# Sharing two of twenty score squares with VectorE and GpSimd in an eight-core attention kernel

### What does this kernel compute?

```python
def taylor_feature_map(x):                     # x: 16 features of a head
    x2 = x[..., :, None] * x[..., None, :]
    off, diag = x2[..., IU, JU], jnp.square(x)
    return jnp.concatenate([ones, x / RRD, diag / (RD * R2), off / RD], axis=-1)
q, k = taylor_feature_map(heads(h @ Wq.T)), taylor_feature_map(heads(h @ Wk.T))
kv = jnp.cumsum(k[..., None, :] * v[..., :, None], axis=2)
y = jnp.einsum('bhtD,bhtdD->bhtd', q, kv)
denom = jnp.sum(q * jnp.cumsum(k, axis=2), axis=-1, keepdims=True) + EPS
x = layernorm(x + merge_heads(y / denom) @ Wo.T)
```

### Which lines change?

In the 12 groups without a norm, blocks 10 and 15 are no longer squared by ScalarE. VectorE copies their scores from PSUM to the ring buffer, which frees the slot, and GpSimd squares them in place; VectorE's mask then waits for GpSimd. In these groups the projection also comes after block 7 instead of 9, and TensorE and VectorE go through their steps in another order. The groups with a norm keep the old order. (Where a step does nothing in a group of a kind, such as `divide` in one with a norm, it is left out.)

```diff
--- before.py
+++ after.py
@@ -214,7 +214,7 @@
         parts_out, rows_in = ([sem(f"{n}{k}") for k in range(2)] for n in ("parts_out", "rows_in"))
         ones_set = sem("ones_set")
         x_scanned, before_done = sem("x_scanned"), sem("before_done")
-        scores_ready, squared, probs_ready = (sem(n) for n in ("scores_ready", "squared", "probs_ready"))
+        scores_ready, squared, copied, pool_squared, probs_ready = (sem(n) for n in ("scores_ready", "squared", "copied", "pool_squared", "probs_ready"))
         probs_used, sums_read = ([sem(f"{n}{a}") for a in range(HALVES)] for n in ("probs_used", "sums_read"))
         weight_done, strips_done = sem("weight_done"), sem("strips_done")
         y_moved, last_moved = [sem(f"y_moved{n}") for n in range(2)], sem("last_moved")
@@ -232,7 +232,10 @@
         N_GROUPS = NB * GROUPS
         n_heads_of = lambda m: HPG if BLOCKS[m][2] == ALL else HPG // 2
 
-        squared_to = lambda g, m: N_BLOCKS * g + m + 1
+        NORM_GROUP = GROUPS - 1
+        SHARED = lambda g: () if g % GROUPS == NORM_GROUP else (10, 15)
+        shared_to = lambda g, m: sum(len(SHARED(n)) for n in range(g)) + sum(n in SHARED(g) for n in range(m + 1))
+        squared_to = lambda g, m: N_BLOCKS * g + m + 1 - shared_to(g, m)
         MASKED = [m for m, (i, a, _) in enumerate(BLOCKS) if a == tile(i) * P // BANK]
         masked_to = lambda g, m: len(MASKED) * g + sum(n <= m for n in MASKED)
 
@@ -249,14 +252,13 @@
         N_PARTS = 2 * UNITS
         PROJECTIONS = [("parts", 0), ("parts", 1), ("values", 0), ("values", 1), ("parts", 2), ("parts", 3), ("values", 2), ("values", 3),
                        ("before", 0)]
-        NORM_GROUP = GROUPS - 1
-        PARTS_AT, OUT_AT, TURN_AT = 9, 1, 18
+        PARTS_AT, OUT_AT, TURN_AT = lambda g: 9 if g % GROUPS == NORM_GROUP else 7, 1, 18
 
 
 
         def jobs_after(g, m):
             b, gi = divmod(g, GROUPS)
-            if m == PARTS_AT and b + 1 < NB:
+            if m == PARTS_AT(g) and b + 1 < NB:
                 yield ("parts", N_PARTS * (b + 1) + gi)
             if gi == NORM_GROUP and b >= 1 and m in (OUT_AT, TURN_AT):
                 yield ("out" if m == OUT_AT else "turn", b - 1)
@@ -268,6 +270,12 @@
         place_of = {user: n for n, user in enumerate(USERS)}
         slot_of = lambda *user: slots[place_of[user] % len(slots)]
 
+        def wait_squared(engine, g, m):
+            if m in SHARED(g):
+                engine.wait_ge(pool_squared, shared_to(g, m))
+            else:
+                engine.wait_ge(squared, squared_to(g, m))
+
         def slot_free(pe, *user):
 
             n = place_of[user] - len(slots)
@@ -275,7 +283,11 @@
                 return
             kind, which = USERS[n]
             if kind == "block":
-                pe.wait_ge(squared, squared_to(*divmod(which, N_BLOCKS)))
+                at_g, m = divmod(which, N_BLOCKS)
+                if m in SHARED(at_g):
+                    pe.wait_ge(copied, shared_to(at_g, m))
+                else:
+                    pe.wait_ge(squared, squared_to(at_g, m))
             elif kind == "parts":
                 pe.wait_ge(split, which + 1)
             else:
@@ -443,7 +455,9 @@
                 if last in MASKED:
                     pe.wait_ge(probs_ready, masked_to(g, last))
                 else:
-                    pe.wait_ge(squared, squared_to(g, last))
+                    for m in range(last + 1):
+                        if BLOCKS[m][0:2] == (i, a) and (m == last or (m in SHARED(g)) != (last in SHARED(g))):
+                            wait_squared(pe, g, m)
                 from_, to = from_of(i, a), halves[a].stop
                 for h in range(HPG):
                     mm = nc.tensor.matmul(sums[STRIP * h:STRIP * h + STRIP, from_:to], v_strips[:, j, HPG * gi + h, :],
@@ -452,6 +466,40 @@
                 mm.then_inc(probs_used[a], 1)
 
             def group(g):
+                at(g, score, 0)
+                at(g - 1, add_step, 5, 1)
+                at(g, score, 1)
+                at(g, score, 2)
+                at(g, score, 3)
+                at(g - 1, add_step, 6, 1)
+                at(g - 1, add_step, 6, 0)
+                at(g, score, 4)
+                at(g, score, 5)
+                at(g - 1, add_step, 7, 1)
+                at(g, score, 6)
+                at(g, score, 7)
+                at(g, score, 8)
+                at(g, score, 9)
+                at(g, add_step, 0, 1)
+                at(g, add_step, 0, 0)
+                at(g, score, 10)
+                at(g, score, 11)
+                at(g, score, 12)
+                at(g, add_step, 1, 1)
+                at(g, add_step, 2, 1)
+                at(g, score, 13)
+                at(g, score, 14)
+                at(g, add_step, 2, 0)
+                at(g, score, 15)
+                at(g, score, 16)
+                at(g, add_step, 3, 1)
+                at(g, score, 17)
+                at(g, add_step, 4, 0)
+                at(g, score, 18)
+                at(g, score, 19)
+                at(g, add_step, 4, 1)
+
+            def norm_group(g):
                 at(g, score, 0)
                 at(g - 1, add_step, 5, 1)
                 at(g - 1, add_step, 6, 0)
@@ -486,7 +534,10 @@
                 at(g, add_step, 4, 1)
 
             for g in range(N_GROUPS + 1):
-                group(g)
+                if g % GROUPS == NORM_GROUP:
+                    norm_group(g)
+                else:
+                    group(g)
 
         @block.scalar
         def _(act):
@@ -512,7 +563,8 @@
 
             for g in range(N_GROUPS):
                 for m in range(N_BLOCKS):
-                    square(g, m)
+                    if m not in SHARED(g):
+                        square(g, m)
                     for kind, which in jobs_after(g, m):
                         if kind == "parts":
                             act.wait_ge(projected, len(PROJECTIONS) + which - N_PARTS + 1)
@@ -612,15 +664,20 @@
                 dve.wait_ge(weight_done, done + 1)
                 nc.vector.tensor_tensor(tile_n(num), tile_n(num), weight[:, :], ALU.mult).then_inc(weight_done, 1)
 
+            def copy_scores(g, m):
+                dve.wait_ge(scores_ready, N_BLOCKS * g + m + 1)
+                buffer_free(dve, g, BLOCKS[m][0])
+                nc.vector.tensor_copy(probs_of(m), scores_of(g, m)).then_inc(copied, 1)
+
             def mask(g, m):
 
-                dve.wait_ge(squared, squared_to(g, m))
+                wait_squared(dve, g, m)
                 diag = probs_of(m)[:, :, 0:P]
                 nc.vector.scalar_tensor_tensor(diag, diag, 1.0, causal[:, None, :].to_broadcast([P, n_heads_of(m), P]), ALU.add,
                                                ALU.mult).then_inc(probs_ready, 1)
 
             def split_low(g):
-                for kind, which in jobs_after(g, PARTS_AT):
+                for kind, which in jobs_after(g, PARTS_AT(g)):
                     low(which, slot_of(kind, which))
 
             def own_step(g):
@@ -646,6 +703,31 @@
                     normalise_rows(nc, dve, rec, b, rows_of, rows_of, here).then_inc(rec["x1_done"], 1)
 
             def group(g):
+                at(g - 1, mask, 19)
+                at(g, mask, 0)
+                at(g, mask, 1)
+                at(g, divide, 0)
+                at(g - 1, sums_out, 1)
+                at(g - 1, sums_out, 0)
+                at(g, divide, 1)
+                at(g, mask, 4)
+                at(g, split_low)
+                at(g, mask, 5)
+                at(g, mask, 6)
+                at(g, copy_scores, 10)
+                at(g, own_step)
+                at(g, mask, 9)
+                at(g, mask, 10)
+                at(g, copy_scores, 15)
+                at(g, mask, 13)
+                at(g, divide, 2)
+                at(g, mask, 14)
+                at(g, mask, 15)
+                at(g, divide, 3)
+                at(g, mask, 18)
+                at(g - 1, next_values)
+
+            def norm_group(g):
                 at(g - 1, sums_out, 0)
                 at(g, norm_step, "sum")
                 at(g - 1, mask, 19)
@@ -657,23 +739,21 @@
                 at(g, mask, 6)
                 at(g - 1, sums_out, 1)
                 at(g, norm_step, "moments")
-                at(g, divide, 0)
-                at(g, own_step)
                 at(g, mask, 9)
                 at(g, split_low)
                 at(g, mask, 10)
                 at(g - 1, next_values)
                 at(g, norm_step, "normalise")
                 at(g, mask, 13)
-                at(g, divide, 1)
                 at(g, mask, 14)
-                at(g, divide, 2)
                 at(g, mask, 15)
                 at(g, mask, 18)
-                at(g, divide, 3)
 
             for g in range(N_GROUPS + 1):
-                group(g)
+                if g % GROUPS == NORM_GROUP:
+                    norm_group(g)
+                else:
+                    group(g)
 
         @block.gpsimd
         def _(pool):
```

(9 more changed lines are left out.)

### Where does the old version spend its time?

The page is one execution under the profiler, slowest core; times in us unless marked ns, Lnnn a source line. Parts: engine busy times, 40 slices in busy tenths (PEclk is TensorE's granted clock), DMA queues, the critical chain, the costliest instruction groups (busy, mean ns, idle before and its releaser), DMA issues. The chain is left out here.

```text
span 597.7 us, 10526 instructions; the slowest of 8 cores (583.2 to 597.7 us)
## 1 busy us (share of the span) xinstructions
PE 522.1 (87%) x3496; PEld 281.0 (47%) x3496; DVE 391.4 (65%) x985; ACT 449.1 (75%) x743; POOL 138.4 (23%) x175
## 2 busy tenths in 40 slices
PE   2956999999999999999999999974799899895865
PEld 1622333333343333343334334442678788774654
DVE  1511444455768546775466659975799999988466
ACT  1444999999989999989999932452589888884545
POOL 8000000000001000010000101923566566555234
PEclk9957999999999999999999989985799999997679
DMA  7899987758776788778771146000000000000000
GB/s 181 213 138 235 197 177 158 150 125 184 167 161 135 127 174 188 166 98 179 115 156 26 20 99 196 2 0 1 1 1 2 1 2 2 2 2 0 0 2 18
DMA packets 22263, 56.75 MB, mean 95 GB/s; under 512 B 6209, under 2 KB 8642, under 8 KB 21954
## 3 DMA queue, kind: packets, MB, share of 16 engines
q1 hardware_dynamic: 22178, 56.03, 45.5%
q10 hardware_dynamic: 32, 0.07, 0.1%
HBM read 34.84 MB, written 17.04 MB: 87 GB/s over the span
## 5 line engine op out<-in xcount | busy, mean ns | idle before, releaser
L511 ACT ACTIVATE att_probs<-att_slot 128x1024 f32<-128x1024 f32 (+2 forms) x320 | 269.2, 997 | 22.3 <-PE att_slot L419 16.0
L619 DVE SCALAR_TENSOR_TENSOR att_probs<-att_probs,att_causal 128x256 f32<-128x256 f32 x192 | 96.3, 512 | 109.7 <-ACT att_probs L511 108.3
L449 PE MATMUL att_sums<-att_probs,att_v_strips 128*32 128x512 f32 (+3 forms) x1536 | 158.8, 502 | 0.9 <-issue 0.6
L419 PE MATMUL att_slot<-att_q_rows,att_k_rows 49*128 49x512 f32 (+3 forms) x768 | 130.7, 409 | 15.3 <-DMA att_k_rows<-parts 7.9
L419 PEld LDWEIGHTS att_slot<-att_q_rows,att_k_rows 49*128 49x128 f32 x768 | 63.6, 189 | 140.4 <-ACT att_probs L511 108.4
L120 POOL TENSOR_TENSOR rec_rstd<-rec_var_eps,rec_neg_half 128x8 f32<-128x8 f32 (+1 forms) x6 | 9.9, 1644 | 362.5 <-DVE rec_var_eps L113 362.5
L449 PEld LDWEIGHTS att_sums<-att_probs,att_v_strips 128*32 128x32 f32 x1536 | 33.8, 108 | 50.5 <-issue 42.3
L496 ACT ACTIVATE att_hi<-att_slot 128x1024 fp32r<-128x1024 f32 x16 | 16.4, 1025 | 26.3 <-PE att_slot L375 17.3
L1285 PE MATMUL mix_ring<-mix_c_xk,mix_from_ck 128*128 128x256 f32 x112 | 29.7, 411 | 6.6 <-DVE mix_c_xk L1594 6.6
L532 DVE SCALAR_TENSOR_TENSOR att_lo<-att_slot,att_hi 128x1024 fp32r<-128x1024 f32 x16 | 19.6, 1225 | 19.7 <-ACT att_hi L496 19.7
L593 DVE TENSOR_TENSOR y_strips<-att_sums,att_before 128x512 f32<-128x512 f32 x32 | 22.0, 686 | 11.2 <-PE att_sums L449 11.2
(11 more groups left out here) (238 smaller groups left out, 861.3 us busy)
## 6 DMA issues: line engine op xcount, KB each, us to landing
att_q_rows<-parts SPq DMA_DIRECT2D x96, 128.0 KB, 4.1
att_k_rows<-parts SPq DMA_DIRECT2D x96, 128.0 KB, 6.7
parts<-att_hi SPq DMA_DIRECT2D x16, 512.0 KB, 3.3
parts<-att_lo SPq DMA_DIRECT2D x16, 512.0 KB, 4.0
den<-in_xT SPq DMA_DIRECT2D x4, 512.0 KB, 9.9
rec_x_in_tok<-in_x SPq DMA_DIRECT2D x4, 512.0 KB, 5.9
num<-y_strips SPq DMA_DIRECT2D x63, 32.0 KB
den<-y_strips SPq DMA_DIRECT2D x63, 32.0 KB
```

The costliest lines, as they stand in the source:

```text
L419: mm = nc.tensor.matmul(slot[:, to:to + queries.stop - queries.start], k_rows[gi % 2][rows, h, keys], q_rows[gi % 2][rows, h, queries], st ...
L449: mm = nc.tensor.matmul(sums[STRIP * h:STRIP * h + STRIP, from_:to], v_strips[:, j, HPG * gi + h, :], probs[i % RING][:, h, from_ - lo_:to ...
L511: nc.scalar.activation(probs_of(m), scores_of(g, m), ACT.Square).then_inc(squared, 1)
L619: nc.vector.scalar_tensor_tensor(diag, diag, 1.0, causal[:, None, :].to_broadcast([P, n_heads_of(m), P]), ALU.add, ALU.mult).then_inc(prob ...
```

### How fast was the old version?

| | |
|---|---|
| time, median of the runs | 599.67 us |
| the profiled execution's own time | 599.56 us |
| span of the slowest core in it (core 3) | 597.7 us |
| spans of the eight cores | 583.2 to 597.7 us |
| busy share of the span, PE / DVE / ACT / POOL | 87% / 65% / 75% / 23% |
| instructions on PE / DVE / ACT / POOL | 3496 / 985 / 743 / 175 |

### Faster or slower?

Faster: a run takes 0.55% less time than it did.

The changed kernel took 596.18 us beside 598.67 us for the kernel before (medians of 20 executions each). The ratio is 0.9945, with a 95% interval of 0.9927 to 0.9962: 3.3 us faster. Both medians include some executions in which a die ran at a lower granted clock and took longer; the ratios leave these out. A second comparison, among the experiments, gave 0.9911 (0.988 to 0.9942). The forecast was 589.5 us, 10 us faster.

What follows compares the result with a forecast made beforehand. The prediction took ScalarE to pace the attention, with TensorE taking over near 17 us a group; 0.85 us a plain group, 10 us in all, gave 589.5 us, 8 times in 10 between 581 and 599.

Steps and rivals of the forecast that it cites:

- That ScalarE paces the plain groups and that taking two squares off it helps: Attention: ScalarE, busy 19.24 to 20.00 of 20 us, is the pacer or close; two squares fewer give at most 17 us.
- The 1.44 us a group: Plain groups: estimated ScalarE time for one 1024 and one 512 square, 0.91 and 0.53 us; 17 us over 12 groups.
- That TensorE stops the gain near 17 us: Groups with a projection: TensorE's adds, projection and score blocks, about 17 us, become the pacer before all is gained.
- That all 12 plain groups gain the same, 10 us in all: Attention: each plain group gains 0.85 us, 10 us in all, below the 17 us ceiling.
- VectorE's fixed order: Plain groups: VectorE copies block 10 late or waits for GpSimd, TensorE stalls, 1 us more each: 612 us; slower 0.07.
- That groups without a projection gain as much: Plain groups without a projection: the same 0.85 us was expected as for every plain group.
- That a core's gain is the time's gain: Whole kernel: the 10 us from the plain groups was taken in full off the kernel's time, giving 589.5 us.

### Why was the prediction half right?

The prediction took 0.85 us off each of the 12 plain groups, those without a norm, and so 10 us off the kernel; 3.3 us were measured. The gain there is comes mainly from the squares shared: with them 17.64 us instead of 18.31 us in an ordinary group with a projection. What was missing has three parts, told below: a core gained 6.8 us and not 10 up to the attention's last add, mainly because a mask of VectorE collides with GpSimd's new square (1.9 us); 0.6 us of that is given back behind the add; and the slowest core, whose time counts, gained less than the mean core.

**That ScalarE paces the plain groups and that taking two squares off it helps: right.** The order of the changed kernel with all 20 squares on ScalarE takes 18.31 us in a group with a projection, with the two shared 17.64 us. The 1.44 us a group that it estimated to come off ScalarE were too much as the profile counts it: the squares' busy time fell from 269.2 to 257.9 us, 0.94 us in each of the 12 groups.

**That TensorE stops the gain near 17 us: right.** With all ScalarE squares of the plain groups after the first and all copies cut to one column, a group with a projection takes 17.28 us, and TensorE is busy for all of it. So of 18.51 us at most 18.51 - 17.28 = 1.23 us could be had. The working names two adds, a projection and the score blocks, 2 x 1.06 + 1.98 + 20 x 0.35 = 11.1 us; its 17 us needs the group's other ten adds, which it doesn't name. The forecast of 0.85 us a plain group was met in six groups: 18.51 to 17.64 us, or 0.87 us. That it fits so well is in part luck: 0.85 us isn't worked out from the terms, and 0.20 of the 0.87 us came from the new order, for which the prediction has no term.

**That all 12 plain groups gain the same, 10 us in all: wrong. This is the step that failed.** The term measured 6.8 us over groups 1 to 15 of a core (281.5 to 274.7 us, from one group's first score to the next one's). Beside the six groups with 0.87 us, group 4 gained 0.56, the two without a projection and without a step of their own (13 and 14) 0.46 each, group 8 lost 0.1 and group 12 lost 1.1 us: these five gained 0.3 us between them. In group 0, which starts under a halved clock and varies by some 10 us from core to core, no gain can be read. Unforeseen, the four groups that end a batch gained 1.25 us together from the order around them. Of this 0.6 us is given back at once: the new order leaves VectorE both halves of the last sums to read after the last add, which takes it 1.29 us instead of 0.69 us, and the next stage starts that much later.

**The main cause of the shortfall on a core: a mask of VectorE that collides with GpSimd's new square.** In groups 8 and 12 VectorE has one more step, which collects a core's own sequence (0.74 and 1.28 us), placed between the copy of block 10 and the mask of block 9. It delays the mask into GpSimd's square of block 10, and the mask then takes 2.38 us instead of 0.68 us, ending 0.5 us after the square; in group 12 TensorE idles 1.16 us for it and ScalarE 1.20 us in turn. Moving that one step to the end of the group took group 8 from 18.53 to 17.87 us and group 12 from 17.61 to 16.39 us: 1.9 us of the 3.2 us that were missing on a core. That GpSimd's square is what holds the mask is shown by a run in which the square was cut to one column and the step left in its place: two masks then took 1.29 us together, and the two groups 17.86 and 16.39 us. The Trainium skill, GPSIMD Engine Reference, Specifications, states that GpSimd's SBUF interfaces are shared with VectorE, with contention for instructions with two SBUF inputs. The trace agrees: the mask has two SBUF inputs. The division's reciprocal, with one, took its usual 0.94 us beside a square.

The prediction had named VectorE's fixed order as the way in which the time could grow, but at the copy; the copy came in time, and the price was paid at the mask behind it. With copies and GpSimd's squares of one column the ordinary plain groups stayed at 17.64 and 16.18 us, so there the hand-off of 3.5 us (VectorE's copy and GpSimd's square of block 10) costs nothing.

**That groups without a projection gain as much: wrong size.** They had the most to gain, ScalarE being busy all the time: 16.63 us, and TensorE alone needs 15.23 us. By the 1.44 us of the prediction, an estimate, ScalarE alone would need about 16.63 - 1.44 = 15.19 us. They took 16.17 us, of which ScalarE was busy 15.70 us on core 3: its busy time fell by 0.93 us, and it is still nearly full. The new order by itself cost these groups 0.25 us (16.88 us with all squares on ScalarE). Why the squares left take longer than the estimate wasn't taken apart further; it isn't the hand-off.

**That a core's gain is the time's gain: wrong, and only in part explained.** The time is that of the slowest of eight cores. Over the executions compared the mean core gained 4.6 to 5.8 us and the slowest 3.5 to 4.2 us. Of the 6.8 us, 0.6 is given back behind the last add on every profiled core. And in 3 of 16 profiled cores the stall in group 12 was followed by 6.8 us of halved clock, which cost such a core 3.0 us in groups 1 to 15 (277.7 instead of 274.7 us); in one of the two executions it was the slowest core. None of 16 cores of the kernel before had that. This accounts for 0.6 us of the mean (3.0 x 3 / 16). The two leave 5.6 us, beside the 4.6 and 5.8 us that were measured. Why the slowest core stands 1.3 to 1.5 us further from the median core than before stays open: the halved clock would do it on the cores that have it, but with the step moved, and no halved clock in these groups in the one execution profiled, it still stood 4.7 us from the median (six executions), beside 3.8 us before and 5.1 and 5.3 us in the changed kernel. That the time gains from moving the step was not shown either: its ratio of 0.9915 (0.9878 to 0.9953) can't be told from those of the changed kernel, 0.9945 and 0.9911, and its mean core, 586.9 us, not from 587.9 and 586.7 us, where 1.9 us less was due. What keeps it from showing is open.

### What carries over to other kernels?

When work moves to GpSimd, go through what VectorE does at the same moment, in every kind of group: here VectorE's masks, with two SBUF inputs, waited out GpSimd's squares. So what TensorE needs next belongs ahead of GpSimd's work, and a step that can wait belongs behind everything. Multiply a gain per group only by the groups that share the same steps: here six of twelve did and gained 0.87 us each, and five others gained 0.3 us between them. Look also at what a new order leaves for the end, behind the last group: here 0.6 us. Where the time is that of the slowest of eight cores, a stall in one place can also go with a halved clock on some of them, here on 3 of 16.

### What did the runs show of the hardware?

- Holding goes both ways between VectorE and GpSimd. A mask of 0.68 us took 2.38 us beside a GpSimd square that takes 2.27 us by itself, on 16 of 16 profiled cores; it ended 0.5 us after the square. In reverse, that square took 2.86 us beside a two-input VectorE step of 1.28 us, and a square of 4 elements a partition, 0.31 us at its shortest, took 1.19 us beside it.
- GpSimd squares 1024 f32 a partition in 2.27 us and 512 in 1.15 us, and VectorE copies them from PSUM in 1.23 and 0.68 us.
- A stall of 1.16 us in TensorE was followed by half its clock (1.2 instead of 2.4 GHz) for 6.8 us on 3 of 16 cores. On the other 13 the same group, with a granted clock of 1.00, lost only the stall, so the stall alone doesn't decide it. The Trainium skill, TensorE: Matmul & The Clock Gate, Part 1, says that a gate lets through half the pulses of the clock or all of them, by how busy the array has been. These cores agree: one of them was busy 3.84 of 5 us ahead of the fall, where the stretch before had 4.76. Elsewhere in the profile, two cores show a third value, 0.81, from 344 us on.
